# Engine programs merged from a table of letters in a two-layer attention block

## The edit

The grid remains as the list `PIECES`, but no engine walks it any more. The program of each engine is a merge of lines: one for each kind of head step, one for the weight units, and one each for the groups of pieces. A table `ORDER` holds one string of letters for each engine, and a letter says which line gives the next instruction group. The strings stand for a merge that took, of the lines whose waits were met, the one with the lowest slot. On TensorE `s`, `t`, `a` are scores, turn and products of a head, `u` the start product of a weight unit, `b` the pieces that build an attention's inputs, `f` the pieces after an attention. Pieces with two halves are split in two letters. On ScalarE the hidden step (`up`) is split in two, `f` and `g`, and weight loads have their own line `w`. A few waits are added, among them one on `gate_made`, one on `row0_summed`, one on `w_low` and one on `start_read`, where the order of the grid had stood in for them.

```diff
-EXP_LAG, TURN_LAG, SPLIT_LAG, AV_LAG, OUT_LAG = 1, 2, 3, 4, 5
+ORDER = {
+    "tensor": (
+        "uuububbubbubububbssussttsbbsutastabsbtaustaustuastasutatasstaustastastasutastastasutastafsftastasb"
...
+        "affstabbstaffstabfstabfstastasfffftastasstasftatasfftastsbffatffffastffffabbstaffstabbstaffstabstabf"
...
+        "staffstatffatffffaaffffaffffffffffffffffffffffff"
+    ),
+    "vector": (
+        "nunuutbuuubunuubunutuummbmumlumlubmlumlumlubsmulumlmlumlsumlmulmlumlsmulmlmlusmulmnlmnlmltttsmlbm"
...
+    ),
...
-FIRST_UNITS = (-9, -8, -7)
-UNIT_START = -5
-UNIT_SLOTS = 0.8
-TENSOR_ORDER = ["scores", "pieces", "turn", "products"]
...
-        def stream(first_steps, last_steps, piece):
-            for slot in range(FIRST_SLOT, LAST_SLOT + 1):
-                for step, lag in first_steps:
-                    if 0 <= slot - lag < HEADS:
-                        step(slot - lag)
-                for name, stage_name, b in pieces_at(slot):
-                    piece(name, stage_name, b)
-                for step, lag in last_steps:
-                    if 0 <= slot - lag < HEADS:
-                        step(slot - lag)
+        def in_order(engine, lines):
+            done = dict.fromkeys(lines, 0)
+            for letter in ORDER[engine]:
+                step, each = lines[letter]
+                step(*each[done[letter]])
+                done[letter] += 1
...
-            stream([(sums, OUT_LAG), (minimum, 0), (low_half, SPLIT_LAG)], [], piece)
+            in_order("vector", {"s": (sums, groups), "m": (minimum, heads), "l": (low_half, heads), "u": (split_low, units)}
+                     | {x: (piece, pieces_of("vector", x)) for x in "btnf"})
...
-            for slot in range(FIRST_SLOT, LAST_SLOT + 1):
-                for what in TENSOR_ORDER:
...
+            in_order("tensor", {"s": (scores, heads), "t": (turn, heads), "a": (products, heads),
+                                "u": (start_product, [x for x in units if x[0] in SP_OF]),
+                                "b": (piece, halves("b")), "f": (piece, halves("f"))})
```

More of the change, by code:

```diff
@@ L78 @@
 ROW_NORM = {"ffn0": 0, "mid": 2, "ffn1": 3}
-OFFSETS = dict(build=-2, norm=1, tr=2, q0=4, qk0=4, v=6, q1=8, qk1=9, mask=10, trc=7, tro=6, out=8, stats1=8,
-               norm1=9, tr1=10, up0=12, up1=13, down0=14, up2=15, down1=16, up3=17, down2=19, down3=21)
+OFFSETS = {'build': -2,
+ 'norm': 1,
+ 'tr': 2,
+ 'q0': 4,
+ 'qk0': 4,
+ 'v': 6,
+ 'q1': 8,
+ 'qk1': 9,
+ 'mask': 10,
+ 'trc': 7,
+ 'tro': 6,
+ 'outg': 8,
+ 'out': 8,
+ 'stats1': 8,
+ 'norm1': 9,
+ 'tr1': 10,
+ 'up0': 12,
+ 'up1': 13,
+ 'down0': 14,
+ 'up2': 15,
+ 'down1': 16,
+ 'up3': 17,
+ 'down2': 19,
+ 'down3': 21,
+ 'trc2': 1,
+ 'router': 3}
@@ L133, in schedule @@
         if a == 2:
-            add(first, "build2", b, (o["tr"] - 1, "trc"))
+            add(first, "build2", b, (o["trc2"], "trc"))
         add(first, f"build{a}", b, (0, f"stats{n}"), (o["norm"], f"norm{n}"), (o["tr"], f"tr{n}"), (o["q0"], "q0"),
@@ L142, in schedule @@
             add(first, "route", 0, (0, "stats2"), (o["norm"], "norm2"), (o["tr"], "tr2"),
-                *((o["tr"] + 1 + n, name) for n, name in enumerate(ROUTER)))
-            turned_at = first + o["tr"] + len(ROUTER)
+                *((o["router"] + n, name) for n, name in enumerate(ROUTER)))
+            turned_at = first + o["router"] - 1 + len(ROUTER)
         if a == 0:
-            add(end, "ffn0", b, (o["trc"], "trc"), (o["trc"] + 1, "outg"))
+            add(end, "ffn0", b, (o["trc"], "trc"), (o["outg"], "outg"))
         add(end, ("ffn0", "mid", "ffn1")[a], b, (o["tro"], "tro"), (o["out"], "out"))
@@ L155, in schedule, with acts_on, line_of, pieces_of @@
                 (f["down2"], "down2"), (f["down3"], "down3"))
-    for n, u in enumerate(UNITS):
-        at.append((unit_slot(n), "unit", u, n))
     return sorted(at, key=lambda x: x[0])
 PIECES = schedule()
[L162 to L168, removed]
+ACTS = {"tensor": ("tr", "trc", "tro", "q", "qk", "v", "outg", "out", "up", "down", "rkeys", "rhidden", "rscores"),
+        "scalar": ("tr", "trc", "tro", "qk", "v", "up", "rhidden"),
+        "vector": ("stats", "norm", "tr", "trc", "tro", "qk", "v", "out", "down3", "rsums", "rmeans", "rmask"),
+        "gpsimd": ("mask", "stats", "row", "qk", "v", "up")}
+IN_HALVES = ("v", "outg", "out", "up0", "up1", "up2", "up3", "down0", "down1", "down2", "down3")
+def acts_on(engine, name, stage, b):
+    if name.startswith("up") and engine in ("vector", "gpsimd"):
+        return is_last(stage, b) == (engine == "vector")
+    return name in ACTS[engine] or name.rstrip("0123456789") in ACTS[engine]
+def line_of(engine, name, stage):
+    if engine != "tensor":
+        for start, letter in (("tr", "t"), ("stats", "n"), ("norm", "n"), ("row", "r"), ("mask", "k")):
+            if name.startswith(start):
+                return letter
+    return "b" if stage in ("build0", "build1", "build2", "route") else "f"
+def pieces_of(engine, letter):
+    return [x[1:] for x in PIECES if acts_on(engine, *x[1:]) and line_of(engine, *x[1:3]) == letter]
 def order(named):
@@ L375, in program @@
         o_v = out.rearrange("b (t p) d -> b p t d", p=P)
-        def stream(first_steps, last_steps, piece):
-            for slot in range(FIRST_SLOT, LAST_SLOT + 1):
-                for step, lag in first_steps:
-                    if 0 <= slot - lag < HEADS:
-                        step(slot - lag)
-                for name, stage_name, b in pieces_at(slot):
-                    piece(name, stage_name, b)
-                for step, lag in last_steps:
-                    if 0 <= slot - lag < HEADS:
-                        step(slot - lag)
+        def in_order(engine, lines):
[4 more added lines that the diff above has]
+                done[letter] += 1
+        heads = [(j,) for j in range(HEADS)]
+        groups = [(GROUP * n + GROUP - 1,) for n in range(HEADS // GROUP)]
+        units = [(u, n) for n, u in enumerate(UNITS)]
         block = stack.enter_context(nc.Block())
@@ L435, in _ @@
             sp.dma_start(bg_row, rows[:, 5, :]).then_inc(sem("bg_loaded"), 16)
[L437 to L445, removed]
+            in_order("sync", {
+                "x": (load_x, [(b,) for b in range(1, B)]),
+                "m": (load_mask, [(b,) for b in range(B)]),
+                "c": (load_ctx, [(n,) for n in range(len(CONTEXTS))]),
+                "k": (stack_half, [(AT[int(k[5]), b], int(name[2])) for _, name, k, b in PIECES if name in ("qk0", "qk1")]),
+                "s": (store, [(b,) for _, name, k, b in PIECES if name == "down3" and k == "ffn1"]),
+                "w": (load_router, [()])})
             sp.wait_ge(sem("stored"), 16 * OWN)
@@ L511, in outputs @@
             def outputs(j):
[L512 to L526, removed]
+                a, b = attention(j)
+                g = j % H // GROUP
+                pool.wait_ge(sem("o_sum"), j // GROUP + 1)
+                if j < GROUP:
+                    pool.wait_ge(sem("start_product"), SP_OF["o2"] + 1)
+                if g == 0 and j >= H:
+                    pa, pb = attention(j - H)
+                    pool.wait_ge(*product("tro", ("ffn0", "mid", "ffn1")[pa], pb))
+                pool.tensor_tensor(
+                    o_tok[:, :, g * GROUP * HD:(g + 1) * GROUP * HD].rearrange("p t (h f) -> p t h f", f=HD),
+                    osum[:, :, :].rearrange("p (t h) f -> p t h f", h=GROUP),
+                    orec[:, :].rearrange("p (t h) -> p t h", h=GROUP).unsqueeze(3).to_broadcast([P, TT, GROUP, HD]),
+                    ALU.mult).then_inc(sem("o_ready"), 1)
+            in_order("gpsimd", {"o": (outputs, groups)} | {x: (piece, pieces_of("gpsimd", x)) for x in "bnrkf"})
         @block.scalar
@@ L572, in piece @@
             def piece(name, k, b):
[L573 to L577, removed]
-                    act.wait_ge(*product(name, k, b))
+                if name.startswith("tr"):
+                    act.wait_ge(*product(name, k, b))
+                    place = count(CONTEXTS, (name, k, b)) - 1 if name == "trc" else 0
+                    if place:
+                        _, old_k, old_b = CONTEXTS[place - 1]
+                        if old_k == "ffn0":
+                            act.wait_ge(sem("gate_made"), sum(c[1] == "ffn0" for c in CONTEXTS[:place]))
+                        else:
+                            act.wait_ge(*product("v", old_k, old_b))
                     dst = CH if name == "trc" else XH[side(k)]
@@ L601, in piece @@
                                    ACT.Copy).then_inc(sem("v_high"), 1)
[L602 to L619, removed]
                 elif name == "rhidden":
@@ L623, in piece, with hidden_sum, hidden_high @@
                                    bias=smalls[:, RB1:RB1 + 1]).then_inc(sem("router_relu"), 1)
+            def hidden_sum(name, k, b):
+                n = HIDDEN.index((name, k, b))
+                act.wait_ge(*product(name, k, b))
+                if not n:
```

(74 more changed lines are left out.)

64 lines of the change are left out of this document (44 added, 20 removed).

## What the kernel has to compute

```python
# layer 0 (16 heads of 16 features)
t = t + attn(norm(t), mask) @ Wo.T + bo
t = t + (ctx @ Wg.T + bg)
t = t + relu(norm(t) @ W1.T + b1) @ W2.T + b2
# layer 1
r = relu(mean over blocks of 64 keys of sequence 0 @ r_w1.T + r_b1) @ r_w2.T + r_b2
keep = sigmoid(r) > 0.5
t = t + causal_attn(norm(t), blocks outside keep masked) @ sa_out_w.T + sa_out_b
t = t + cross_attn(norm(t), keys and values from ctx) @ ca_out_w.T + ca_out_b
return t + relu(norm(t) @ ff_w1.T + ff_b1) @ ff_w2.T + ff_b2
```

## The kernel as it stood

| | |
|---|---|
| median of three runs | 558.24 us |
| profiled execution, its own time | 559.26 us |
| its span on the slowest core | 557.5 us |
| spans of the 8 cores | 547.1 to 557.5 us |
| TensorE matmul busy | 453.5 us (81%) |
| TensorE weight load busy | 421.0 us (76%) |
| VectorE busy | 443.3 us (80%) |
| ScalarE busy | 385.5 us (69%) |
| GpSimd busy | 194.5 us (35%) |

### One profiled run, no edit

How to read it: one execution, slowest core, us unless ns; L and a number is a source line. 1 busy time by engine, 2 the same in 40 slices (tenths; PEclk the granted TensorE clock), 3 DMA queues, 4 the chain that set the end, 5 groups by cost and what they waited for, 6 DMA issues and landing times.

```text
span 557.5 us, 13278 instructions; the slowest of 8 cores (547.1 to 557.5 us)
## 1 busy us (share of the span) xinstructions
PE 453.5 (81%) x4598; PEld 421.0 (76%) x4598; DVE 443.3 (80%) x1323; ACT 385.5 (69%) x888; POOL 194.5 (35%) x247
## 2 busy tenths in 40 slices
PE   3839979799699979979888778788779877988857
PEld 3739868699588878978878677677679766877847
DVE  2768998969889978988878999998885989678322
ACT  2337787588567668678667778787777877876513
POOL 2352412433444344425435323232344224411410
PEclk9966587889989979989989988998899989998959
DMA  6586761320230220220210413140411303000000
GB/s 179 152 150 177 154 141 42 88 66 6 54 96 20 68 67 2 59 76 1 69 47 2 106 30 96 30 110 16 108 27 52 96 12 95 15 21 1 1 20 19
DMA packets 56001, 35.88 MB, mean 64 GB/s; under 512 B 6016, under 2 KB 52096, under 8 KB 55936
## 3 DMA queue, kind: packets, MB, share of 16 engines
q1 hardware_dynamic: 51760, 27.44, 19.2%
q10 hardware_dynamic: 4176, 7.60, 5.5%
HBM read 13.53 MB, written 1.05 MB: 26 GB/s over the span
## 4 chain that ended last, share of the span: by engine, by line
PE 48%; DVE 25%; ACT 10%; issue 9%; DMA 4%; POOL 3%; SPq 1%; DVEq 0%; ACTq 0%; PEldq 0%; POOLq 0%
PE PT L935 9%; PE T L893 9%; PE T L895 8%; PE T L894 8%; DVE PL L711 5%; PE SC L924 4%; DVE xhat L738 4%; PE T L975 3%; PE AV L951 3%; DVE PR L691 3%; DVE bn L722 2%; ACT PR L569 2%; ACT hf L613 2%; DVE nmax L685 2%; PE T L873 2%
## 5 line engine op out<-in xcount | busy, mean ns | idle before, releaser
L556 ACT ACTIVATE PH<-PT 128x512 f16<-128x512 f32 (+1 forms) x208 | 117.0, 563 | 49.5 <-PE PT L935 48.5
L711 DVE TENSOR_TENSOR PL<-PT,PH 128x512 f16<-128x512 f32 (+1 forms) x208 | 133.8, 643 | 14.6 <-ACT PH L556 14.5
L935 PE MATMUL PT<-ident,PR 128*128 128x128 f32 x768 | 131.0, 294 | 14.0 <-DVE PL L711 10.8
L569 ACT ACTIVATE PR<-PR,nmax 128x256 f32<-128x256 f32 (+1 forms) x288 | 123.2, 479 | 5.2 <-DVE nmax L691 4.4
L935 PEld LDWEIGHTS PT<-ident,PR 128*128 128x128 f32 x768 | 97.1, 153 | 23.9 <-issue 19.2
L924 PE MATMUL SC<-KS,QS 96*128 96x256 bf16 (+1 forms) x416 | 82.6, 283 | 14.1 <-DMA KS<-parts 8.9
L893 PE MATMUL T<-XH,WH 128*128 128x256 f32 x232 | 76.8, 331 | 2.5 <-DVE XL L744 1.7
L951 PE MATMUL AV<-V,PH 128*128 128x49 bf16 x768 | 71.0, 190 | 7.8 <-DVE osum L704 7.7
L691 DVE CUSTOM_DVE_ANT_0 PR<-SC,mask_add 128x256 f32<-128x256 f32 x160 | 60.7, 416 | 13.7 <-PE SC L924 13.5
L894 PE MATMUL T<-XL,WH 128*128 128x256 f32 x232 | 70.4, 303 | 0.0
L895 PE MATMUL T<-XH,WL 128*128 128x256 f32 x232 | 70.0, 302 | 0.0
(11 more groups left out here) (131 smaller groups left out, 1105.9 us busy)
## 6 DMA issues: line engine op xcount, KB each, us to landing
QS<-parts SPq DMA_DIRECT2D x156, 64.0 KB, 2.8
KS<-parts SPq DMA_DIRECT2D x156, 64.0 KB, 2.7
X<-weights ACTq DMA_DIRECT2D x17, 256.0 KB, 4.6
ctx_tok<-ctx_in SPq DMA_DIRECT2D x9, 256.0 KB, 3.1
spare<-weights ACTq DMA_DIRECT2D x6, 256.0 KB, 5.1
hf<-weights ACTq DMA_DIRECT2D x6, 256.0 KB, 3.6
X<-x SPq DMA_DIRECT2D x5, 256.0 KB, 4.7
mask_add<-mask SPq DMA_DIRECT2D x5, 256.0 KB, 2.8
```

Source lines behind the costliest of these rows:

```text
L556: act.activation(PH[j % RING_T][:, blocks(a), :], PT[j % 2][:, blocks(a), :], ACT.Copy).then_inc(sem("p_high"), 1)
L569: ins = act.activation(probs, scored, ACT.Exp, bias=nmax[:, j % RING_P, qt:qt + 1], scale=-1.0)
L711: dve.tensor_tensor(PL[j % RING_T][:, at, :], PT[j % 2][:, at, :], PH[j % RING_T][:, at, :], ALU.subtract).then_inc(sem("p_low"), 1)
L935: ins = pe.transpose(PT[j % 2][:, block_of(kc, qt), :], PR[:, j % RING_P, qt, kc * P:(kc + 1) * P], ident[:, :])
```

## Timing with the edit

The kernel now needs 3.9% less time.

The merged kernel took 536.11 us, the median of four runs (534.93 to 538.7), beside 558.32 us before: a ratio of 0.961 with a 95% interval of 0.957 to 0.965. The profiled execution took 536.54 us, with a span of 534.7 us on the slowest core and 528.5 to 534.7 us over the eight cores. All eight cores gained.

The account below looks back on a forecast made before the run. With TensorE and VectorE both nearly full, the prediction held that only idle time, mostly an order problem, could be won. 558.2 us less 15 for token waits, less 3 for other waits, plus 3 for new waits gave about 543, range 529 to 557.

Parts of the forecast that it names:

- a third to a half of 38 us of waits for normalized tokens, 15 us, because VectorE must still deliver: TensorE's turning steps: of 30.6 + 7.4 us waiting for normalized tokens, 15 us won, as VectorE has little free time.
- 3 us from the other waits: TensorE's waits for low halves of probabilities (8.7 us) and sums of four heads (7.1 us): 3 of 15.8 us won.
- 3 us for new waits: Some 3 us lost to new waits where the order table's durations differ from the chip's.
- The start, of which "most" was left: TensorE's 8.9 us wait for the first stack of keys, a chain of loads and builds, mostly left as it is.
- the tail: Steps behind the last head hang on one another, so this stretch was to stay as it is.
- the sum: The forecast's arithmetic over the whole kernel: 558.2 - 15 - 3 + 3 gives about 543 us.
- the work is unchanged and only idle time can be won: Whole kernel: the same work remains, so any gain must come from idle time between instructions.
- The other side: engines wait for each other in new places, 10 us, and the kernel ends near 565 us: Wrong table durations delay each head 0.05 us, 10 us over 208 heads; chance 0.12 for slower by over 0.5%.
- the splits of the weight units: Splits squeezed between the first heads, named with the 10 us of delays as leading to near 565 us.

## Review

### Why the prediction was right, and which steps of it were off

The forecast was 543 us with a range of 529 to 557 us. The kernel took 536.1 us against 558.3 us, so the direction and the range held, the mechanism held in the main, and the gain of 22 us was larger than the 15 us forecast.

**Main cause.** TensorE had stood idle at the turning steps of normalized tokens for a VectorE that was late: 41.7 us in 21 waits over the span before, 12.8 us in 13 waits after. The merge puts ready work of the heads ahead of these steps, with orders on the other engines that match. The span fell by 22.8 us, TensorE's idle time by 25.4 us (104.0 to 78.6), and its busy time did not fall (453.5 and 456.1 us). With these turning steps alone put one head earlier again on TensorE in the merged order, the kernel took 566.9 us and the waits came back (29.3 us between 112 and 502 us, against 3.4). That shows that the merge needs this place. It does not show that the place is enough: in the old grid, with these steps alone moved behind the products of their slot, the kernel took 553.3 us beside 557.8. The cause of the full 22 us is the order of all engines together, and the share of this place in it is not measured.

**The step "a third to a half of 38 us of waits for normalized tokens, 15 us, because VectorE must still deliver".** The mechanism is right and is what the kernel with these steps alone moved in the grid shows. Its waits for tokens fell from 29.0 to 4.8 us, and the waits for the low halves of the probabilities (8.7 to 22.8 us) and for the sums of four heads (7.1 to 16.9 us) took 23.9 us back. Alone the place gave 4.4 us, not 15. In the merge the forecast size came out: over the last 160 heads, which hold 21.7 of the 22.8 us of span, the waits for tokens fell from 26.6 to 3.0 us, and 9.1 us of this came back as waits for low halves (8.7 to 14.2 us) and for the minimum ahead of scores (nothing to 3.6 us). That leaves 14.5 us, where the forecast had 15 less 3 for new waits. It is a difference of waits, not a price that a run measured.

**The step "3 us from the other waits".** In 112 to 502 us the waits for sums fell from 7.1 to 0.8 us, those for low halves rose from 8.7 to 14.9 us: 15.8 us before, 15.7 after. The two together gave nothing as waits, because the low halves took back what the sums gave. But in the grid, the first products of each group put behind the next scores, on top of the moved turning steps, took the kernel from 553.3 to 549.0 us, so on top of the other move TensorE's place for sums is worth 4.4 us. The term had about the right size as a gain of the order and was wrong as a saving of wait time for the two together.

**The step "3 us for new waits".** The new wait for the minimum ahead of scores is 6.7 us in 112 to 502 us, so this term was too small. The wait goes with scores that run one head further ahead than in the grid (at 71 of 208 turns), and the lead pays: with it taken away on TensorE alone that wait was gone and the kernel took 541.0 us, 4.9 us more.

**The start, of which "most" was left.** The wait of 8.9 us for the first stack of keys is gone, but the first scores start at 41.9 us instead of 38.2, and the merged order up to head 34 alone gives 557.0 us beside 557.8. Leaving it was right. So was the tail, 41.8 us behind the last scores before and 43.4 after.

**What the sum lacked.** It said that the work is unchanged and only idle time can be won. VectorE's busy time fell from 443.3 to 430.8 us with the same instructions, 9.0 us of it in the norm, which no longer starts right behind GpSimd's addition of a bias row. In the grid the first of a norm's two instructions, started 0.10 us behind that addition of 1.26 us, took 1.31 us instead of 0.40 us and ended 0.15 us after it. The Trainium skill, in "SBUF — State Buffer", section "SBUF: two separate sides", says that VectorE (in an instruction that uses two ports or has two inputs in SBUF) and GpSimd share one pair of ports as an exclusive lock, which the first to start holds for its whole instruction. The trace agrees for the addition. For GpSimd's mask multiplication it does not, as far as GpSimd's recorded spans can be trusted: a norm's first instruction, started 0.12 us behind a multiplication of 1.99 us, took 0.70 us, and the second ran in 0.40 us while the multiplication still went on. Whether the shorter norms are part of the 22 us is open: two merged variants had them and took 566.9 and 577.8 us.

The sum also left out TensorE's clock. After an idle wait of 3.32 us the granted clock was 0.50, the 1.2 GHz level, for the next 4.8 us of full work, and the turning step took 1.11 us instead of 0.63. The Trainium skill, in "TensorE: Matmul & The Clock Gate", section "HAM oscillation — how this bites in real kernels", has idle gaps throttle the engine again, which these windows agree with. In the change itself little of the gain shows there: over the last 160 heads the granted clock rose from 0.95 to 0.98, and TensorE's busy time fell by 2.2 us. With the turning steps early again, 9.2 us of the lost 28.3 us of span were matmuls that took longer, at granted clocks of 0.904 and 0.907 on the two dies against 0.932 and 0.931.

**The other side: engines wait for each other in new places, 10 us, and the kernel ends near 565 us.** It did not come, but it is real. Its sum does not add up, though: 10 us against the gain of 15 us end near 553 us, and the splits of the weight units, which were to bring the rest, had no figure. The merged places of the pieces with the head rhythm of the grid took 577.8 us. The turning steps one whole slot later on all engines in the grid took 576.7 us. All pieces behind the products on TensorE alone took 676.5 us. In the last, 68.8 of the 121.1 us of added span were TensorE busy longer with the same matmuls, at a granted clock of 0.847 on the slowest core. The strings of the merge were laid out to agree across the engines, and these three show what orders cost that do not.

**What stays open.** Two places on TensorE gave 9.1 us in the grid, and the other 13 of the 22 us are not taken apart. The norms that no longer start behind GpSimd's addition, and ScalarE's waits at turned tokens (52.2 to 21.8 us), are read from the traces and were not moved alone.

### What to carry to other kernels

When an engine waits at one kind of step again and again while the engine it waits for is busy, put a unit of ready work ahead of the step, and then look where the wait comes back: here 24 us removed alone gave 4.4 us, since 23.9 us returned at the next two places. The orders of several engines that work through fixed programs are one object; changing the place of a step on one engine without its partners cost up to 119 us. Price an order also by what it makes run side by side (the pair of norms at 0.73 or 2.6 us) and by the clock after each gap.

### What the runs showed of the hardware

- A VectorE norm pair that takes 0.73 us alone took 1.64 to 2.64 us when it started about 0.1 us behind GpSimd's addition of 1.26 to 1.29 us, in eight of 23 cases of the grid, and again in the same eight after TensorE's order had been changed. Beside GpSimd's mask multiplication of 1.94 to 1.99 us a pair took 1.02 to 1.11 us.
- TensorE's granted clock was still 1.00 ahead of a 3.32 us wait, 0.50 behind it (the 1.2 GHz level), and remained 0.50 through 4.8 us of unbroken work.
- Twenty turning steps moved by one head on one engine changed the time of the whole kernel by 5.7% (536.1 to 566.9 us), with the other four programs untouched.
